# Graph kernel: every third square of the first attention on VectorE, and the target rows spread two gather groups later

## The edit

The rule for the square is now by the piece's number k in the attention, k % 3 == 2 instead of k % 4 == 3; the gradient's attention ("back") keeps one in four. The wait for ka and the spread of its 50 rows stand ahead of gather group 17, not 15.

```diff
-        ALIAS_AT, XK_AT, GK_AT, HD_AT = 768, 15, 37, 29
+        ALIAS_AT, XK_AT, GK_AT, HD_AT = 768, 17, 37, 29
...
-        def squared_late(b):
-
-            return b == 3
+        def squared_late(name, k, b):
+
+            return k % 3 == 2 if name == "attend" else b == 3
...
-                if not squared_late(b):
+                if not squared_late(name, k, b):
                     last = act.activation(tanh[b], tanh[b], ACT.Square)
...
-                if squared_late(b):
+                if squared_late(name, k, b):
                     dve.tensor_tensor(tanh[b], tanh[b], tanh[b], ALU.mult)
```

## What the kernel has to compute

```python
def get_H(xx):
    z = xx @ W_fc.T
    e = jax.nn.sigmoid(jnp.concatenate([z[src], z[dst]], axis=-1) @ W_attn.T)
    emax = jax.ops.segment_max(e, dst, num_segments=n)
    w = jnp.exp(e - emax[dst])
    denom = jax.ops.segment_sum(w, dst, num_segments=n)
    h = jax.ops.segment_sum(w / denom[dst] * z[src], dst, num_segments=n)
    h1 = jax.ops.segment_sum((h @ W_encK.T + b_encK)[src], dst, num_segments=n)
    K = _mlp3(h1, K_w0, K_b0, K_w1, K_b1, K_w2, K_b2)
    ue = (h @ W_p1.T + b_p1)[src] + (h @ W_p2.T + b_p2)[dst]
    U = _mlp3(ue, U_w0, U_b0, U_w1, U_b1, U_w2, U_b2)
    E_new = jax.ops.segment_sum(K[src] * U, dst, num_segments=n)
    return jnp.sum(E_new)
dHdx = jax.grad(get_H)(x)
return dHdx @ J.T - dHdx @ D.T
```

## Baseline

| what | before |
|---|---|
| median of three runs | 9449.99 us |
| profiled execution, its span | 9455.71 us, 9453.9 us |
| busy: PE, DVE, ACT, POOL | 4884.9, 4608.6, 2818.8, 5441.5 us |
| gathers of the table a2 (POOL L486, 832 of them) | 1139 ns each on average |
| squares by ScalarE, in both attentions (L1033) | 246, 1521 ns each |
| from 4750 to 5000 us (attention, phase 0): ACT, DVE busy | 245.52, 232.01 of 250 us |
| from 5250 to 5500 us (attention, phase 1): ACT, DVE busy | 245.43, 234.39 of 250 us |
| first gather of a2; last chain piece of the gathers (the DMA that stores them) | 5605.49 us; 6938.56 us |
| the backward pass first reads xd | 8142.78 us |

### One profiled run, no edit

The page is one execution under the profiler, slowest core; times in us unless marked ns, Lnnn a source line. Parts: engine busy times, 40 slices in busy tenths (PEclk is TensorE's granted clock), DMA queues, the critical chain, the costliest instruction groups (busy, mean ns, idle before and its releaser), DMA issues.

```text
span 9453.9 us, 77287 instructions
## 1 busy us (share of the span) xinstructions
PE 4884.9 (52%) x27914; PEld 2630.0 (28%) x27914; DVE 4608.6 (49%) x6100; ACT 2818.8 (30%) x2192; POOL 5441.5 (58%) x5420
## 2 busy tenths in 40 slices
PE   1000007999457777775577756344430035038976
PEld 0000006888113233231222222244430023032333
DVE  5789746777000000000398950488875410428870
ACT  0111110000000000000298940366657500429850
POOL 4777777777777777777610027688877777320000
PEclk6555555555578988987798975667665568559986
DMA  8887216444598989999799999455559848538767
GB/s 188 307 299 236 53 52 138 148 148 153 207 414 358 414 361 377 399 362 415 267 285 268 283 219 365 139 201 203 201 212 373 308 151 340 183 84 285 262 223 291
DMA packets 1203136, 2404.24 MB, mean 254 GB/s; under 512 B 566439, under 2 KB 818794, under 8 KB 1171354
## 3 DMA queue, kind: packets, MB, share of 16 engines
q1 hardware_dynamic: 996986, 2076.35, 61.8%
q0 software_dynamic: 187136, 170.29, 6.9%
q10 hardware_dynamic: 18720, 153.79, 4.2%
HBM read 1606.44 MB, written 711.62 MB: 245 GB/s over the span
## 4 chain that ended last, share of the span: by engine, by line
POOL 37%; DMA 26%; issue 12%; PE 11%; ACT 7%; ACTq 4%; DVE 2%; SPq 1%; DVEq 1%; POOLq 0%
POOL arena L486 18%; DMA arena<-cells_w 14%; POOL xd L489 9%; POOL cells_w L489 9%; DMA arena<-cells_c 8%; PE ps L699 5%; ACT arena L1031 3%; ACTq L1030 3%; ACT arena L1029 2%; PE ps L788 2%; DMA arena<-hot 1%; PE ps L880 1%; ACTq L2271 1%; PE ps L1162 1%; PE ps L1054 1%
## 5 line engine op out<-in xcount | busy, mean ns | idle before, releaser
L699 PE MATMUL ps<-arena 128*64 128x458 f32 (+2 forms) x7252 | 1345.0, 653 | 663.1 <-DMA arena<-cells_w 661.6
L486 POOL DMA_INDIRECT arena<-t_a,arena x832 | 947.9, 1139 | 1090.8 <-DMA t_a<-arena 837.7
L1054 PE MATMUL ps<-arena 128*33 128x400 f32 x6336 | 1173.1, 525 | 297.7 <-DVE arena L1049 289.8
L489 POOL DMA_INDIRECT sorted<-arena x832 | 843.8, 1014 | 289.9 <-issue 289.9
L489 POOL DMA_INDIRECT xd<-arena x832 | 832.0, 1000 | 260.9 <-issue 253.2
L717 DVE COPY carry<-ps 64x128 f32<-64x128 f32 (+1 forms) x5 | 1.5, 296 | 2006.1 <-PE ps L699 2006.1
L489 POOL DMA_INDIRECT cells_c<-arena x832 | 810.4, 974 | 293.5 <-issue 293.5
L486 POOL DMA_INDIRECT arena<-t_kv,idx x832 | 826.3, 993 | 258.7 <-issue 252.9
L489 POOL DMA_INDIRECT cells_w<-arena x832 | 813.7, 978 | 276.6 <-issue 276.6
L699 PEld LDWEIGHTS ps<-arena 128*64 128x64 f32 (+1 forms) x7252 | 425.5, 147 | 1579.0 <-issue 813.2
L1054 PEld LDWEIGHTS ps<-arena 128*33 128x33 f32 x6336 | 368.3, 115 | 1100.3 <-issue 662.9
(11 more groups left out here) (536 smaller groups left out, 9104.9 us busy)
## 6 DMA issues: line engine op xcount, KB each, us to landing
arena<-cells_w SPq DMA_DIRECT2D x245, 3200.0 KB
arena<-cells_c SPq DMA_DIRECT2D x294, 800.0 KB, 6.2
arena<-cells_turned SPq DMA_DIRECT2D x200, 800.0 KB, 8.2
cells_w<-arena SPq DMA_DIRECT2D x49, 3200.0 KB, 22.2
weighed_cells<-arena SPq DMA_DIRECT2D x68, 1600.0 KB, 14.2
arena<-weighed_cells SPq DMA_DIRECT2D x68, 1600.0 KB, 7.2
cells_c<-arena SPq DMA_DIRECT2D x50, 1600.0 KB, 5.8
cells_turned<-arena SPq DMA_DIRECT2D x100, 800.0 KB, 5.4
```

What stands on the lines that cost most here:

```text
L486: return pool.indirect_dma_start(dst, None, table, bass.IndirectOffsetOnAxis(ap=index, axis=0))
L489: return pool.indirect_dma_start(table, bass.IndirectOffsetOnAxis(ap=index, axis=0), source, None)
L699: mm = pe.matmul(bank[base + k][g * f:(g + 1) * f, 0:m], rows_of, tile[:, g * width + at:g * width + at + m], start=first, stop=last, skip ...
L1054: last = pe.matmul(bank[4 * h + c][64 * kind:64 * kind + 33, 0:400], own[:, t, :], moving[:, 400 * c:400 * c + 400], start=t == 0, stop=do ...
```

## On the chip

Change in run time: -0.38%.

The kernel takes 9409.82 us (median of seven runs, 9404.7 to 9416.38) against 9449.13 us before (seven runs, 9428.79 to 9453.63): 39 us less by the medians. The ratio of the means is 0.9962, 95% interval 0.9951 to 0.9973. The profiled execution spans 9413.0 us, 40.9 us less than before.

A forecast was written before the change was run, and what follows sets the result against it. The prediction took ScalarE to bound the attention and GpSimd what follows, from its first gather until the backward pass reads xd. Sum: 9450 - 35 (idle wait filled) - 8 (attention) = 9407 us, range 9387 to 9430.

The forecast's parts named there:

- The step on GpSimd as what sets the end: GpSimd, first gather to read of xd: two more groups fill the 35.04 us wait for ka; all 35 us come off.
- The step on the attention: Attention, 196 pieces: one square in three moves the bound to VectorE, 0.07 us less a piece, at most 13 us, 8 counted.
- The other side: Edge network beside the gathers: its later start counts, idle time only moves, 11 us added, 9458 us; no separate chance given.
- the rival: Same as The other side: edge network steps share memory and ports with the gathers and set their pace (1.56 against 1.25 us).

## Looking back

### Why the prediction was right, and where it was not

**The main cause of the measured 39 us is the idle time of GpSimd that two more groups of gathers filled.** A group is 16 gathers of the table a2; ka is the other table, made by VectorE, which GpSimd spreads into the edge array xk. GpSimd runs its program in order. Before the change it reached the wait for ka at 5913 us and stood there for 35.0 us. The profile names no releaser for this wait, but VectorE's last copy into ka starts at 5947.28 us and GpSimd goes on at 5948.39 us. Now, with two more groups ahead of the wait, it arrives after ka is made and waits for nothing. With the later spread alone the kernel took 0.9957 of the time before (interval 0.994 to 0.9973), as much as with both parts (0.9962). With one group instead of two 14.3 us of idle time stayed and the gain was about half, 21.9 us by the medians. So the gain follows the idle time filled.

**The step on GpSimd as what sets the end held.** The forecast took 35 us, the idle stretch, whole, because from there to the backward pass's first read of xd (the array of the results) GpSimd waited for data only once, for 7.7 us. That reading was wrong: in the same stretch it also waited 7.3 us for the stores of the gathers and four times for 1.2 to 2.2 us. It did no harm, as none of these waits grew by more than 0.1 us with the change. The stretch from GpSimd's first gather to its last put became 42.6 us shorter: 34.8 us are the waits ahead of xk (50.0 us in total before, 15.2 us after). The other 8 us are two waits for a store and a load where the gathers end and the puts begin, 15.0 us together before (7.3 and 7.7 us) and 5.7 us after, less 1.7 us more for issuing the stores of the gathers (30.3 to 32.0 us). The two waits don't follow the change: with the spread where it was and only the squares changed they were 6.2 us, with the spread ahead of group 16 13.6 us, ahead of group 21 16.0 us. Nor is the stretch itself the same from profile to profile: with the squares alone it was 8.5 us shorter than before. The 8 us are not claimed for the change.

**The step on the attention failed.** The forecast said that with one square in three a piece (128 x 1600 pairs of nodes, 196 of them in two phases) falls from 4.29 us, set by ScalarE, to 4.22 us, set by VectorE, and counted 8 of the 13 us that this gives. Measured it was none. From the first tanh of the attention to the first gather it is 941.1 us before and 944.4 us after; over the two profiles with one square in four it is 940.8 and 941.1 us, over the four with one in three 939.2 to 944.4 us. With the squares alone the kernel took 0.9994 of the time before, an interval (0.9985 to 1.0004) that by itself would leave room for the 8 us.

The term was mis-sized, and by what the forecast had named as a reason to count less: the DMA that turns (transposes) cells_c, the edge counts, keeps nearly the same pace, some 8.7 us for two pieces. It took this for a limit of phase 0 alone, since the chain of waits of phase 1 ran through ScalarE. By this reading phase 0, whose chain ran 94.8% through these DMAs already, had nothing to give, and half of the 13 us was the most to count. But the turns run through both phases, on the queue that also loads the counts, with the DMA engines busy throughout (a share of 1.07 from 4664 to 5540 us). ScalarE at 2 x 4.29 = 8.58 us for two pieces hid them in phase 1. Once ScalarE was faster the chain of phase 1 too ran 96.7% through these DMAs. With the later spread and the transposing DMAs taken out the attention took 869.6 us from VectorE's first slope to its last with one square in four and 860.4 us with one in three, and the first gather came 8.9 us earlier (one execution of each): some 9 us are real, and it is the turns that withhold them. Whether they do it by their traffic or by the wait of the queue for each of them no run separated.

On DMA transposes the Trainium skill, "DMA: Bandwidth & Descriptors", § Latency and other measured facts, gives an effective 261 GB/s for a source that isn't contiguous. Here half a tile of 128 x 3200 two-byte values, 0.82 MB, takes 8.4 us from issue to landing (median), or about 98 GB/s; it shares the engines with a load and a store of the same size each, and all three together moved 277 GB/s in this stretch. So the trace shows no transpose at the page's rate.

**That the forecast of 9407 us was only 3 us too low is luck.** 8 us were counted for the attention that did not come, and 42.6 instead of 35 us came off GpSimd's stretch, 2.6 us of it lost to its later first gather; these 8 us more have no cause in the change that a run shows.

**The other side, a later start of the edge network that counts** because its steps share memory and ports with the gathers, did not come at this distance, but a limit was near. The first use of xk came 9 us later (6015.5 to 6024.6 us), the weights that VectorE makes ahead for the last attention ended 21 us later (the last begins at 7522.3 instead of 7501.0 us), and GpSimd asks for the join that VectorE does behind them 40 us earlier (7564.2 instead of 7604.4 us): from the last of these weights to the asking it is 42 instead of 103 us. With the spread four groups later still GpSimd waited there for 42.3 us instead of 2.3 us and the kernel took 1.0003 of the time before; by that run the join follows the start of the last weights by 13.2 us, so of the 42 us only some 30 were free. The pace of the gathers, which the rival made the cause, was not it: in that run the puts into xd began at 6903.3 us, 1289.3 us behind the first gather, against 1301.2 us with two groups. What makes the start of the edge network count is this join.

### What to carry to other kernels

An engine that runs in order and stands at a wait has room for the independent work that fills the idle stretch. Count it in the engine's own pitch (16 gathers were 20.6 us here, the idle stretch 35 us), move no more than that, and then look at who needs the delayed work next: the gain ends where the room there does.

When an engine is lightened, look not only at its partner but at every repeating unit that has the same period, the DMA queue's too. The chain of waits of phase 1 named ScalarE alone, at 8.59 us for two pieces, while the turns stood at 8.74 us beside it. The signs were there before the change: a full DMA share (1.07) while the chain ran through an engine, and a chain of phase 0 that ran through the turns.

### What the runs showed of the hardware

GpSimd's indirect DMAs beside the edge network are slower at certain moments. The timeline of the kernel before, early in the edge network:

```profile
6096.24 0.95 POOL L486 DMA_INDIRECT arena<-t_a,arena  x1 [0.30 <-issue]
...
6098.58 2.29 DVE L1968 SCALAR_TENSOR_TENSOR arena<-arena 128x2048 f32<-128x2048 f32 x1
6098.74 2.95 POOL L486 DMA_INDIRECT arena<-t_a,arena  x1 [0.31 <-issue]
6100.79 4.42 DVE L1972 SCALAR_TENSOR_TENSOR arena<-arena 128x512 f32<-128x512 f32 x4
...
6102.00 4.05 POOL L486 DMA_INDIRECT arena<-t_a,arena  x1 [0.30 <-issue]
```

A gather takes 0.95 us, and these two, which fall on VectorE's operations with two inputs from SBUF, take 2.95 and 4.05 us. It fits what the Trainium skill says in "GPSIMD Engine Reference", § 1. Specifications: GpSimd's SBUF interfaces are shared with VectorE, and operations with two SBUF inputs contend. That this is the cause was not isolated here. It also bears on the sum: these delays stay with the edge network wherever it lies. With the spread six groups later than before the gathers fell from 947.9 to 919.4 us of busy time and the puts rose from 832.0 to 856.4 us, which is 4 us less together. With both parts they came to 941.7 and 838.2 us, as much together as before; with the move alone to 929.4 and 840.2 us, 10 us less; and with the move alone and without the transposing DMAs to 941.3 and 842.5 us, 4 us more. So moving two groups out of the busy stretch saved nothing beyond the idle time that can be told from the scatter of single profiles.
